# Longer DMA rows for weights and biases, and a rearranged start, in a GRU with an int8 FFN

### What is the reference?

```python
gi = x @ W_ih + b_ih
gh = h @ W_hh + b_hh
r = sigmoid(i_r + h_r); z = sigmoid(i_z + h_z)
n = tanh(i_n + r * h_n)
h_new = (1.0 - z) * n + z * h
...
scale = max(absmax(h_new), 1e-7) / 127; q = clip(round(h_new / scale))
out = x + float16((q @ weight.T) * scale * w_scale + bias)
```

### What was edited?

The host lays out W_ih, W_hh and the FFN weights so that each of the 128 partitions reads one long row. W_ih comes in 7 pieces in place of 12: two of 128x512, then five of 128x1024 (4 KB rows where 2 KB rows were). W_hh's n part comes in 2 loads in place of 4, the biases in 2 in place of 4. GpSimd adds the biases before T3 and not after it, and also makes T3's low part. The token biases are no longer loaded: ScalarE copies them from the summed biases, in four copies of 64x512 between the splits of T3 and T1, and GpSimd subtracts them at the end of step 0. T4 is made in step 1 and not in step 2, and VectorE splits T1 in step 3 and not in step 2.

```diff
-        whh = sb("whh", [P, K, G])
-        wih = sb("wih", [P, K, G])
+        whh_rz = sb("whh_rz", [P, K, N0])
+        whh_n = sb("whh_n", [P, K, RZ])
+        wih = sb("wih", [P, 3, K, RZ])
+    PIECES = ((0, 0, 1), (0, 1, 2), (1, 0, 2), (2, 0, 2), (0, 2, 4), (1, 2, 4), (2, 2, 4))
...
@@ sync engine
-            for piece in range(3 * K):
-                k, cols = piece // 3, slice((piece % 3) * RZ, (piece % 3 + 1) * RZ)
-                sp.dma_start(wih[:, k, cols], W_ih[k * P:(k + 1) * P, cols]).then_inc(wih_loaded[piece], 16)
+            for piece, (i, k0, k1) in enumerate(PIECES):
+                sp.dma_start(wih[:, i, k0:k1].rearrange("p k n -> p (k n)"),
+                             W_ih[:, (i * K + k0) * RZ:(i * K + k1) * RZ]).then_inc(wih_loaded[piece], 16)
                 if piece == 1:
                     load_x0(1)
-                if piece == 7:
+                if piece == 4:
                     load_x(1, 1)
-            sp.wait_ge(wih_loaded[4], 16)
+            sp.wait_ge(wih_loaded[2], 16)
...
-            for vec, tile in ((b_ih, bias_rzn), (b_hh, bias_hh)):
-                gates = vec.rearrange("(a g h c) -> h a g c", a=1, g=3, h=2)
-                for half in range(2):
-                    sp.dma_start(tile[half * B:(half + 1) * B].rearrange("p (g c) -> p g c", g=3),
-                                 gates[half].broadcast_to([B, 3, HALF])).then_inc(biases_loaded, 16)
+            for half in range(2):
+                sp.dma_start(bias_rows[half * B:(half + 1) * B].rearrange("p v c -> p (v c)"),
+                             biases[half:half + 1].broadcast_to([B, 6 * HALF])).then_inc(biases_loaded, 16)
+            sp.wait_ge(wih_loaded[3], 16)
+            for i in range(K):
+                sp.dma_start(whh_rz[:, i], W_hh_rz[:, i * N0:(i + 1) * N0]).then_inc(whh_rz_loaded[i], 16)
...
+                sp.dma_start(whh_n[:, 2 * j:2 * j + 2].rearrange("p k n -> p (k n)"),
+                             W_hh_n[:, 2 * j * RZ:(2 * j + 2) * RZ]).then_inc(whh_n_loaded[j], 16)
...
@@ body(trip), trip 0: the four loads of token biases go
-                    sp.wait_ge(t_lo_ready, 1)
...
-                            sp.dma_start(tiles[half].rearrange("p (g c) -> p g c", g=2),
-                                         gates[half][:, 0:2].broadcast_to([P, 2, HALF])).then_inc(tok_biases_loaded, 16)
@@ gpsimd
-            def add_tok_biases():
-                pool.wait_ge(tok_biases_loaded, 64)
-                pool.tensor_tensor(bias_first, bias_first, u2, ALU.add).then_inc(tok_bias_sums, 1)
-                pool.tensor_tensor(bias_step, bias_step, u2_step, ALU.add).then_inc(tok_bias_sums, 1)
-                pool.wait_ge(tok_bias_sums, 2)
-                pool.tensor_tensor(bias_step, bias_step, bias_first, ALU.subtract).then_inc(tok_biases_ready, 1)
             split_x_lo(1, 1)
-            pool.wait_ge(wih_lo_ready, 3 * K)
-            make_t(T3)
-            pool.wait_ge(biases_loaded, 64)
+            pool.wait_ge(biases_loaded, 32)
             pool.tensor_tensor(bias_rzn[:, 0:RZ], bias_rzn[:, 0:RZ], bias_hh[:, 0:RZ], ALU.add
                                ).then_inc(biases_ready, 1)
+            pool.wait_ge(wih_lo_ready, len(PIECES))
+            make_t(T3)
             make_t(T1)
             pool.wait_ge(t_ready, 2)
             make_t(T2)
+            pool.wait_ge(t_hi_ready, 1)
+            pool.tensor_tensor(t_lo[:, T3], t_raw[T3], t_hi[:, T3].bitcast(F32), ALU.subtract).then_inc(t_lo_ready, 1)
...
@@ wino_work: s == 0 gains the subtraction, s == 1 loses add_tok_biases and gains make_t(T4) from s == 2
+                    if isinstance(trip, int) and trip == 0:
+                        pool.wait_ge(tok_biases_copied, 4)
+                        pool.tensor_tensor(bias_step, bias_step, bias_first, ALU.subtract).then_inc(tok_biases_ready, 1)
...
@@ scalar, before step 0
             split_t_hi(T3, 1)
+            act.wait_ge(biases_ready, 1)
+            for half, tile in enumerate((bias_first, bias_step)):
+                for rows in HEADS:
+                    act.activation(tile[rows], bias_rzn[HEADS[half], 0:RZ], ACT.Copy).then_inc(tok_biases_copied, 1)
             split_t_hi(T1, 2)
             split_t_hi(T2, 3)
...
-                    elif is_step(t, 2):
+                    elif is_step(t, 1):
                         split_t_hi(T4, 4)
@@ vector: split_t_lo(T3, 1) goes from s == 0, split_t_lo(T1, 2) moves from s == 2 to s == 3
```

More of the change, by code:

```diff
@@ L4, with gru_int8_kernel @@
 from concourse import mybir
-def gru_int8_kernel(nc, x_cols, x, cond, W_ih, W_hh, b_ih, b_hh, weight_t, w_scale, ffn_bias, out):
+def gru_int8_kernel(nc, x_cols, x, cond, W_ih, W_hh_rz, W_hh_n, biases, weight_t, w_scale, ffn_bias, out):
     F32, F32R = mybir.dt.float32, mybir.dt.float32r
@@ L48, in gru_int8_kernel @@
         ffn_w = sb("ffn_w", [P, K, D], BF16)
-        bias_rzn = sb("bias_rzn", [P, 3 * HALF])
-        bias_hh = sb("bias_hh", [P, 3 * HALF])
+        bias_rows = sb("bias_rows", [P, 2, 3 * HALF])
+        bias_rzn, bias_hh = bias_rows[:, 0], bias_rows[:, 1]
         bias_hn = bias_hh[:, RZ:]
@@ L61, in gru_int8_kernel @@
         s_lo = sb("s_lo", [P, 4, 2, P], F32R)
-        b11, b12 = wih[:, 0:2, 0:RZ], wih[:, 0:2, RZ:N0]
-        b21, b22 = wih[:, 2:4, 0:RZ], wih[:, 2:4, RZ:N0]
+        b11, b12 = wih[:, 0, 0:2], wih[:, 1, 0:2]
+        b21, b22 = wih[:, 0, 2:4], wih[:, 1, 2:4]
         T1, T2, T3, T4 = range(4)
-        t_raw = [b11, b22, wih[:, 0:2, N0:], b21]
+        t_raw = [b11, b22, wih[:, 2, 0:2], b21]
         S1, S2, S3, S4 = range(4)
-        s_raw = [wih[:, i // 2, RZ + (i % 2) * HALF:RZ + (i % 2 + 1) * HALF].rearrange("p (c n) -> p c n", c=2)
+        s_raw = [wih[:, 1, i // 2, (i % 2) * HALF:(i % 2 + 1) * HALF].rearrange("p (c n) -> p c n", c=2)
                  for i in range(4)]
-        bias_first, bias_step = wih[:, 0, N0:], wih[:, 1, N0:]
+        bias_first, bias_step = wih[:, 2, 2], wih[:, 2, 3]
         p1_sum = sb("p1_sum", [P, RZ])[:]
-        u2, u2_step = wih[:, 2, N0:], wih[:, 3, N0:]
+        u2, u2_step = wih[:, 2, 0], wih[:, 2, 1]
         u3, v = u2, u2_step
[L76 to L81, removed]
+        tail_x = wih[:, 0, 0].rearrange("p (i c) -> p i c", i=2)
+        tail_y = wih[:, 0, 1].rearrange("p (i c) -> p i c", i=2)
+        tail_rounded = wih[:, 0, 2].rearrange("p (i c) -> p i c", i=2)
+        tail_clipped, tail_acc = wih[:, 0, 3, 0:HALF], wih[:, 0, 3, HALF:]
+        tail_scaled, wscale_half = wih[:, 2, 2, 0:HALF], wih[:, 2, 2, HALF:]
+        fbias_half = wih[:, 2, 3, 0:HALF]
         x_raw = sb("x_raw", [P, 2, K, P])
@@ L125, in gru_int8_kernel @@
         gate = ps_n[:, HALF:]
-        wih_loaded = [sem(f"wih_loaded{piece}") for piece in range(3 * K)]
-        whh_rz_loaded = [sem(f"whh_rz_loaded{k}") for k in range(K)]
-        whh_n_loaded = [sem(f"whh_n_loaded{k}") for k in range(K)]
+        wih_loaded = [sem(f"wih_loaded{piece}") for piece in range(len(PIECES))]
+        whh_rz_loaded = [sem(f"whh_rz_loaded{i}") for i in range(K)]
+        whh_n_loaded = [sem(f"whh_n_loaded{j}") for j in range(2)]
         biases_loaded, h0_loaded = sem("biases_loaded"), sem("h0_loaded")
@@ L167, in gru_int8_kernel @@
         s_ready, s_hi_ready, s_lo_ready = sem("s_ready"), sem("s_hi_ready"), sem("s_lo_ready")
-        tok_biases_loaded, tok_bias_sums, tok_biases_ready = sem("tok_biases_loaded"), sem("tok_bias_sums"), sem("tok_biases_ready")
+        tok_biases_copied, tok_biases_ready = sem("tok_biases_copied"), sem("tok_biases_ready")
         p1_done, p2_done, p6_done = sem("p1_done"), sem("p2_done"), sem("p6_done")
@@ L286, in _ @@
                              ).then_inc(h0_loaded, 16)
-            for vec, tile in ((b_ih, bias_rzn), (b_hh, bias_hh)):
-                gates = vec.rearrange("(a g h c) -> h a g c", a=1, g=3, h=2)
-                for half in range(2):
-                    sp.dma_start(tile[half * B:(half + 1) * B].rearrange("p (g c) -> p g c", g=3),
-                                 gates[half].broadcast_to([B, 3, HALF])).then_inc(biases_loaded, 16)
-            for j in range(2):
[L293 to L297, removed]
+            for half in range(2):
[4 more added lines that the diff above has]
+                sp.dma_start(whh_rz[:, i], W_hh_rz[:, i * N0:(i + 1) * N0]).then_inc(whh_rz_loaded[i], 16)
+            for j in range(2):
+                sp.dma_start(whh_n[:, 2 * j:2 * j + 2].rearrange("p k n -> p (k n)"),
+                             W_hh_n[:, 2 * j * RZ:(2 * j + 2) * RZ]).then_inc(whh_n_loaded[j], 16)
             load_x(2, 0)
             load_x(3, 1)
-            sp.dma_start(ffn_w8[:], weight_t.rearrange("(k p) n -> p k n", p=P)).then_inc(w8_loaded, 16)
+            sp.dma_start(ffn_w8[:].rearrange("p k n -> p (k n)"), weight_t[:]).then_inc(w8_loaded, 16)
             sp.dma_start(wscale_row[:], w_scale.rearrange("n a -> a n").broadcast_to([P, D])
@@ L306, in body @@
             def body(trip):
```

(76 more changed lines are left out.)

### What did one profiled run look like?

One profiled execution on the slowest core, in us unless ns is written; L12 is line 12 of the kernel. 1 busy time (PEld: TensorE's weight loads), 2 busy tenths in 40 slices (PEclk: granted clock), 3 DMA queues, 4 the chain that ended last, 5 costly groups with the idle time before them and its releaser, 6 DMA issues.

```text
span 661.8 us, 10610 instructions
## 1 busy us (share of the span) xinstructions
PE 647.1 (98%) x3423; PEld 365.4 (55%) x3454; DVE 507.4 (77%) x1107; ACT 150.1 (23%) x334; POOL 301.5 (46%) x367
## 2 busy tenths in 40 slices
PE   8998999999999999999999999999999999999996
PEld 4654555655655655555655655655555655655543
DVE  6778778787787787778787787787778787786676
ACT  6413212121121312213121121312213121111111
POOL 1774435543544635435543544635435543532224
PEclk9999999999999999999999999999999999999999
DMA  9920111021111102111021111102011021121111
GB/s 285 324 67 0 33 33 49 17 63 32 32 48 47 48 16 62 33 32 48 16 63 32 32 48 47 48 16 63 32 32 48 16 63 32 33 64 33 33 32 49
DMA packets 21424, 34.69 MB, mean 52 GB/s; under 512 B 3232, under 2 KB 6688, under 8 KB 21408
## 3 DMA queue, kind: packets, MB, share of 16 engines
q1 hardware_dynamic: 21248, 34.29, 18.2%
q10 hardware_dynamic: 160, 0.20, 0.1%
HBM read 26.08 MB, written 8.39 MB: 52 GB/s over the span
## 4 chain that ended last, share of the span: by engine, by line
PE 91%; DVE 3%; POOL 2%; issue 1%; DMA 1%; SPq 1%; ACT 1%; DVEq 0%; POOLq 0%
PE ps_rz L914 34%; PE ps_gi_rz L1017 20%; PE ps_n L921 16%; PE ps_gi_n L1017 9%; PE ps_ffn L938 4%; PE ps_gi_d L1017 3%; PE ps_hT L901 2%; PE ps_gi_rz L893 2%; PE ps_hT L930 1%; DMA wih<-W_ih 1%; PE ps_gi_n L893 1%; PE ps_gi_rz L945 1%; DVE gi L589 1%; SPq L278 1%; DVE wih_lo L574 0%
## 5 line engine op out<-in xcount | busy, mean ns | idle before, releaser
L914 PE MATMUL ps_rz<-whh,hT 128*64 128x512 f32 x1024 | 233.9, 599 | 0.0
L439 POOL TENSOR_TENSOR zh<-rz,h 128x256 f32<-128x256 f32 x64 | 46.8, 731 | 313.5 <-ACT rz L526 313.5
L914 PEld LDWEIGHTS ps_rz<-whh,hT 128*64 128x64 f32 x1024 | 67.8, 136 | 133.1 <-issue 110.1
L921 PE MATMUL ps_n<-whh,hT 128*64 128x256 f32 x1024 | 121.4, 379 | 0.0
L921 PEld LDWEIGHTS ps_n<-whh,hT 128*64 128x64 f32 x1024 | 73.5, 137 | 64.3 <-issue 36.6
L526 ACT ACTIVATE rz<-ps_rz 128x512 f32<-128x512 f32 x64 | 38.2, 597 | 249.4 <-DVE ps_rz L822 249.4
L822 DVE TENSOR_TENSOR ps_rz<-ps_rz,gi 128x512 f32<-128x512 f32 x64 | 44.8, 699 | 46.5 <-PE ps_rz L914 46.5
L488 ACT ACTIVATE hT<-ps_hT 128x256 f32<-128x256 f32 x64 | 24.6, 384 | 122.7 <-PE ps_hT L901 122.7
L1017 PE MATMUL ps_gi_rz<-wih_hi,x_hi 128*128 128x512 f32 x112 | 49.9, 446 | 0.0
L532 ACT ACTIVATE ps_n<-ps_n 128x256 f32<-128x256 f32 x64 | 23.6, 368 | 112.2 <-DVE ps_n L840 112.2
L363 POOL TENSOR_TENSOR x_lo<-x_raw,x_hi 128x512 fp32r<-128x512 f32 x31 | 40.0, 1290 | 11.4 <-ACT x_hi L477 11.4
(11 more groups left out here) (165 smaller groups left out, 1089.1 us busy)
## 6 DMA issues: line engine op xcount, KB each, us to landing
x_raw<-x_cols SPq DMA_DIRECT2D x31, 256.0 KB, 2.6
x_tok<-x SPq DMA_DIRECT2D x62, 128.0 KB, 2.6
out<-y_tok SPq DMA_DIRECT2D x61, 128.0 KB, 2.3
wih<-W_ih SPq DMA_DIRECT2D x12, 256.0 KB, 4.9
whh<-W_hh SPq DMA_DIRECT2D x4, 512.0 KB, 7.9
whh<-W_hh SPq DMA_DIRECT2D x4, 256.0 KB, 9.7
wih<-b_ih SPq DMA_DIRECT2D x2, 256.0 KB, 3.8
wih<-b_hh SPq DMA_DIRECT2D x2, 256.0 KB, 4.7
```

The costliest lines, as they stand in the source:

```text
L439: pool.tensor_tensor(zh[:], rz[:, HALF:RZ], h[:, s % 2], ALU.mult).then_inc(zh_ready, 1)
L914: last = pe.matmul(ps_rz[half * B:(half + 1) * B, :], hT[:, slot, 2 * j + kh], whh[:, k, half * RZ:(half + 1) * RZ], start=(i == 0), stop= ...
L921: last = pe.matmul(ps_n[half * B:(half + 1) * B, 0:HALF], hT[:, slot, 2 * j + kh], whh[:, k, N0 + half * HALF:N0 + (half + 1) * HALF], sta ...
```

### How long did it take before?

| what | value |
|---|---|
| median of 3 runs | 665.16 us (664.87 to 666.15) |
| the profiled execution's own time | 663.7 us |
| its span | 661.8 us |
| TensorE matmuls busy | 647.1 us (98%) |
| VectorE, GpSimd, ScalarE busy | 507.4 (77%), 301.5 (46%), 150.1 us (23%) |
| chain that ended last, share of TensorE | 91% |
| granted TensorE clock, mean | 0.998 |

### What was expected?

The prediction took TensorE, busy 98% of the span, to set the end. Gains of 1.6 us at the start and 1.9 in step 2, less 0.2 for a new wait, gave 3.3: 665.2 to 661.9 us, range 660.2 to 664.0.

### Faster or slower?

New time over old: 1.0017, so close to no change.

The changed kernel took 666.67 us (median of 22 runs, 665.15 to 669.01) beside 665.66 us for the kernel before (22 runs, 663.92 to 666.70): a ratio of 1.0017, 95% interval 1.0009 to 1.0025. It is slower by 0.17%, or about 1.1 us; between the two medians lie 1.0 us.

A forecast was written before the change was run, and what follows sets the result against it.

The forecast's parts named there:

- 1.6 us won at the start: Start, W_ih's load: last piece lands about 2.5 us earlier with 4 KB rows, less 0.9 us for splits; net 1.6 us.
- The term for the larger splits: Start, before TensorE's first transpose: W_ih's last piece is twice as large, so its two splits take about 0.9 us more.
- With the biases summed before T3 VectorE is ready in time: Step 0: VectorE added at 26.82 us, about a microsecond after the products; with the earlier sum it is ready in time.
- ScalarE's four copies keep up within half a microsecond: Step 0, before ScalarE's table load: four more copies, about 2.4 us, yet it keeps up with earlier TensorE within half a microsecond.
- All 1.9 us of step 2 come back: Step 2: VectorE no longer waits for token biases, so TensorE's idle 1.92 us before 51.88 us goes; all 1.9 us return.
- The way to slower that I named: Start to step 3: biases land only at about 18 us, T2 comes 3 us late; about 666.8 us, chance of slower 0.03.

### Why was the prediction wrong?

The forecast was 661.9 us, 3.3 us faster than 665.2; the kernel took 666.67 us beside 665.66, slower by 1.0 us.

**The main cause** is that the start became longer, where it was to become shorter. Two parts of the change did that, and together they cost about 3 us: without both the kernel was 0.29% faster than before the change (ratio 0.9971, 2.0 us), with both it is 0.17% slower (1.0017). The runs do not say which of them weighs more.

The first part is the loads, above all W_ih in 7 pieces in place of 12. In the two profiled executions it weighs most: TensorE's first transpose came 3.22 us late, and the end of step 0 came 3.53 us late, of which TensorE waited only 0.43 us for the state. With 12 pieces of W_ih and four loads of biases in place of 7 and 2, and T3 first in both, the ratio was 0.9971 and not 1.0001: 2.0 us, with intervals that do not touch. With the sum of the biases first in both it was 1.0000 and not 1.0017: 1.1 us, with intervals that do. Within this part the traces point to W_ih's pieces: the first transpose came at 18.60 to 20.61 us in the four traces with 7 pieces and at 16.31 to 19.20 us in the four with 12, while the biases landed no earlier with their old loads (21.5 us against 20.2). By times alone the two do not stand apart (1.0007 with the 12 pieces alone, 1.0010 with the bias loads alone, each interval over 0.002 wide), and no run changed the bias loads with T3 first.

The second part is the new order on GpSimd: the sum of the biases now stands ahead of T3, and with it a wait for a load that lands at 19.7 to 21.6 us in every trace in which GpSimd waited for it. Put back alone, the old order took the ratio from 1.0017 to 1.0001, with intervals that touch; in the kernel with the smaller pieces and the old bias loads it took it from 1.0000 to 0.9971, with intervals that do not. So the new order costs 1.1 us in the first (0.0016 of 665 us) and 1.9 us in the second. Before the change GpSimd made T3 (2.39 us) while the biases were under way; now it idled 5.60 us, and T3, T1 and T2 all came behind. ScalarE splits T3, T1 and T2 in order before its table load and first sigmoid, so these came late, and the state of step 0 with them.

The two parts feed parallel chains that end within half a microsecond of each other in the trace of the changed kernel, so each undone alone gives back only part of what it is worth.

Point by point:

- *4 KB rows move 389 to 410 GB/s, so W_ih's last piece lands 2.5 us earlier, less 0.9 us for its larger splits: 1.6 us won at the start.* This step failed, with the wrong sign. The last piece landed 1.7 us later (16.05 against 14.36 us) and the first transpose came 3.22 us later. The rate of 390 and more was measured on W_hh in the middle of the stream, and the long rows are not needed for it: before the change 404 GB/s were reached from 10.5 to 12 us too, while W_ih still came in 2 KB rows. At the start it was 243 to 292 GB/s, against 313 to 367 before, and at W_ih's end, beside the biases, 195 to 289. And I counted when the last piece lands, not when the first large one does: ScalarE could start on it at 8.62 us, where the piece of half its size was there at 6.89 us before. TensorE was idle for 3.06 us and its granted clock fell from full to one half. The term for the larger splits was too small as well: the transpose came 3.48 us after the last piece could be split, and 1.95 before, so 1.5 us more and not 0.9; in the three other traces with 7 pieces it came 3.06 to 3.07 us after it, 1.1 us more.
- *With the biases summed before T3 VectorE is ready in time.* Wrong in what it left out: the biases landed at 20.2 us. VectorE still made it (it added the biased input products at 29.01 us, and the sigmoid began at 31.09), but GpSimd had stood still for them. I had read that the sum began at 18.34 us right behind T3 as if the biases had long been there. It only showed that they had landed by then, and the trace of before shows that they only just had. Its last two loads of biases were issued one after the other from 10.97 us on, the second at 11.62, and landed in the median 6.0 us after their issue began, the second 6.4 us after it, at 18.0 us; GpSimd had begun T3 at 15.99 us. So the two rows that show the landing were there to be read (one of SyncE's timeline, one of the DMA view: KB of each load, median us from issue to landing):

```profile
10.97 1.27 SPq L290 DMA_DIRECT2D bias_hh<-b_hh  x2
...
bias_hh<-b_hh SPq DMA_DIRECT2D x2, 192.0 KB, 6.0
```

- *ScalarE's four copies keep up within half a microsecond.* Right as to the copies: they took 2.57 us, and ScalarE then waited another 0.19 us for T2, so the copies held up nothing that T2 did not. The earlier TensorE that they were to keep up with did not come.
- *All 1.9 us of step 2 come back.* Right: the hole of 1.92 us ahead of the transpose at the end of step 2 is gone in the changed kernel. With the order and the loads undone and this part kept, beside the new layouts, the kernel took 663.04 us beside 665.01, 2.0 us faster, which is what was forecast for this part.
- *The way to slower that I named, at 666.8 us with a chance of 0.03,* is half of what happened: biases late, GpSimd waiting ahead of T3, sigmoid late. That mechanism was right, but it left out TensorE's own late start, so that its time came so near 666.67 us is luck. Its chance was far too small: the biases landing "only at about 18 us", its condition, is where the kernel before had them already.

The lost clock cost nothing of its own that shows: in the kernel with the old bias loads, dummy matmuls that kept it full left the ratio at 1.0010, since TensorE then waited 1.44 us for the state. What it costs once T3 is first again, and TensorE's chain alone ends step 0, was not run.

Left open: why the stream is slow until 7.5 us with the large pieces, and how much of that is chance. In all four traces with 7 pieces the third piece could be split only at 8.54 to 9.23 us; in the four with 12 it was at 6.64 to 8.47 us. The Trainium skill ("DMA: Bandwidth & Descriptors", Why a DMA increments its semaphore by 16 and not by 1) says that one load runs on up to 16 engines that finish independently, and that only when all have done so has all its data landed. The trace is in keeping with that and does not prove it: by 8.6 us, when the third piece was there, 1.9 MB had been moved (the slices' GB/s times 1.5 us, added up), while the loads that were complete by then make 1.3 MB.

### What carries over to other kernels?

A wait that is moved ahead of other work in an in-order queue can cost as much as that work could have covered (here up to 1.9 us, with 2.39 us of work moved behind it); an operation that begins without a wait only shows that its input had landed by then, not when. In a pipeline that eats the pieces as they come, the first large piece sets how long the engines starve, and the last one how much work is left after it has landed. And where two chains end within half a microsecond of each other, undo both at once, or the worth of each looks too small.

### What did the runs show of the hardware?

The biases (0.79 MB, a few KB of DRAM spread over 64 partitions in each load) landed late with rows of either length. In the changed kernel, with two loads of 6 KB rows, the second landed 9.65 us after its issue began; with four loads of 1 KB rows in the same kernel the fourth took 9.09 us, and in the kernel before, with 12 pieces of W_ih, 6.4 us. From 13.5 to 15 us, with the biases and W_ih's last pieces under way, the DMA engines were as busy as earlier in the same trace (share 1.06, where it was 1.02 from 9 to 10.5 us) but moved 195 GB/s in place of 410. No run leaves these loads out, so that they are what slows the stream is not shown.

The start differs from one execution to the next: two kernels with the same loads and the same work until W_ih is split had their third piece of W_ih at 8.47 and at 6.64 us, and their first transpose at 19.20 and at 16.75 us. That is 2.5 us, more than most of what was sought here; the two executions were among the slowest and the fastest of their kernels (666.50 us with a median of 665.18, 662.40 with a median of 663.04). The profile of before, at 663.7 us, lies 2 us under the median of 665.66 us; the forecast took the gains from its trace and set them off against the median of three runs.
